# Expert tiles in two lists in order of need, with results gathered beside the last tiles of a mixture-of-experts kernel

### What is the reference?

```python
x = L0_attn_x                                    # 16 x 256 x 256, float32
x = x + 0.5 * ffn(layernorm(x), gate_up_proj, down_proj, router_w)
x = x + attn(layernorm(x), W_K, W_Q, W_V, W_O)   # 16 heads of 128, causal
x = x + 0.5 * ffn(layernorm(x), gate_up_proj, down_proj, router_w)

def ffn(h, gate_up_proj, down_proj, router_w):   # 4096 rows, 8 experts, hidden 176
    probs = softmax(h @ router_w.T)
    vals, idx = top_k(probs, 2)
    vals = vals / vals.sum(axis=-1, keepdims=True)
    # each row: sum over its 2 experts of vals * (silu(gate) * up @ down.T)
    ...
```

### What was edited?

The list of expert tiles is made in two parts, one of 24 tiles and one of 48 (`FIRST`, `LISTS`). An expert's region is cut at certain routing levels (`NEED_LEVELS`), and tiles are put in the order of these levels instead of the order of the experts. In the first layer the first list is made after three of four batches are routed, and its loads wait for the scatters of two batches; in the second layer its loads wait for the scatters of all groups but the last. A list goes through a DMA from one tile a partition to a row of one partition. The second list, and in the first layer the rows from which results are gathered (`result_rows`), are computed by VectorE between expert tiles. In the second layer the gathers of group g wait for the first `enough(g)` tiles stored, and the additions stand in the loop from tile 49 on; outputs are stored from tile 57 on. Batches of the first layer are normalised up to two ahead, and GpSimd computes three batches of `rstd` before the first scatter. Weights are loaded straight to the place of their low half and split there, without staging slots; those of Q and K are loaded during the first loop, and the expert weights of the second layer while the last heads run.

```diff
+FIRST = 24
+LISTS = (FIRST, MT - FIRST)
+LEVELS = G + 1
...
+NEED_LEVELS = (((range(1, 3),), (range(1, 5, 3),)),
+               ((range(4, 8, 3),), (range(4, 7, 2), range(7, 9))))
...
+def enough(g):
+
+    level = min(lv for lv in levels_of(1, 1) if lv > g)
+    return min(MT, max(FIRST + E, TILES * TOPK * level + E - 1))
...
+        def stored(engine, f, count):
+
+            for u in range(2):
+                n = f * MT // UNROLL + len(range(2 * u, count, UNROLL))
+                engine.wait_ge(s_y[u], 16 * n)
+
+        def scatter_part(r):
+
+            return 0 if r < 2 else 1 if r < RB + G - 1 else 2
...
+            def tile_list(f, ph):
+
+                sp.wait_ge(list_step, list_at(f, ph) + list_steps(f, ph))
+                i0, n = ph * FIRST, LISTS[ph]
+                for c, tab in enumerate((tab_row, tab_w)):
+                    sp.dma_start(tab[0:1, i0:i0 + n], list_i[0:n, ph, c:c + 1]).then_inc(s_list, 16)
...
             def ffn_tiles(f):
-                sp.wait_ge(table_step, TABLE_STEPS * f + END_STEP)
-                for e in range(E):
-                    end = sp.value_load(tab_end[0:1, e:e + 1], min_val=0, max_val=E * REGION - P)
-                    sp.dma_start(x_slots[bass.ds(end, P), :], mask[:, 0:D]).then_inc(s_zero, 16)
-                sp.wait_ge(table_step, TABLE_STEPS * (f + 1))
-                sp.wait_ge(s_zero, 16 * E * (f + 1))
-                sp.wait_ge(s_scatter, scattered(RB if f == 0 else RB + G))
-                sp.wait_ge(split_lo, E + f * (VO_CHUNKS + E))
-                def load(i, u):
-                    n = f * MT + i
-                    row = sp.value_load(tab_row[0:1, bass.ds(i, 1)], min_val=0, max_val=E * REGION - P)
-                    if not early(n, UNROLL):
-                        sp.wait_ge(xt_done, n - UNROLL + 1)
-                    sp.dma_start(xin[u], x_slots[bass.ds(row, P), :]).then_inc(s_xin[u], 16)
+                tile_list(f, 0)
+                sp.wait_ge(s_list, 32 * (2 * f + 1))
+                sp.wait_ge(*scattered(2 if f == 0 else RB + G - 1))
+                at = []
                 for i in range(MT):
-                    load(i, i % UNROLL)
+                    if i == FIRST:
+                        sp.wait_ge(s_list, 32 * (2 * f + 2))
+                        sp.wait_ge(s_zero, 16 * E * (f + 1) + 16)
+                        sp.wait_ge(*scattered(RB if f == 0 else RB + G))
+                    if i % UNROLL == 0:
+                        at += rows_of(i)
+                    load_rows(f, i, at[i])
+                    if i == 4:
+                        sp.wait_ge(end_done, f + 1)
+                    if 4 <= i < 4 + E:
+                        zero_end(i - 4)
+                    if i == 16:
+                        tile_list(f, 1)
+                    if f == 0 and 6 <= i < 6 + 2 * QK_CHUNKS and i % 2 == 0:
+                        load_qk(i // 2 - 3)
+                    if f == 1 and i >= OUT_AT and (i - OUT_AT) % 5 == 0:
+                        store_out((i - OUT_AT) // 5)
...
+            sp.wait_ge(y_done, MT)
             for c in range(VO_CHUNKS):
+                load_vo(c)
+            for c in range(E):
+                sp.wait_ge(k_done, (G - 1) * NH + min(NH, -(-FFN_CHUNK * (c + 1) // (2 * KT * DH))))
+                if c >= 6:
+                    sp.wait_ge(wo_done, 2 * ((G - 1) * NH + 4))
+                load_ffn(1, c)
+            sp.wait_ge(s_done, 2 * G * NH)
...
+                step(v.tensor_scalar(hit[:, 0:w + 1], upto[:, 31:32 + w], place, None, ALU.is_le))
+                step(v.tensor_tensor(one, hit[:, 0:w], hit[:, 1:w + 1], ALU.subtract))
...
+            def result_rows(f, g):
+
+                step = stepper(rows_step, 5 * (f * G + g), [0])
+                t0, j = g * TILES, E * spans(f)
+                w = area[:, 2752:3392] if f else area[:, 3776:4224]
+                slots, less = w[:, 0:2 * TILES], w[:, 2 * TILES:4 * TILES]
+                big = w[:, 4 * TILES:4 * TILES + 2 * TILES * j].rearrange("p (t j) -> p t j", j=j)
+                mid = lambda i: spans_at[f][:, i, 0:j].unsqueeze(1).to_broadcast([P, 2 * TILES, j])
+                two = lambda a: a.rearrange("p (s t) -> p s t", s=2)
+                step(v.tensor_copy(two(slots), slot_u[:, :, t0:t0 + TILES]))
+                step(v.tensor_tensor(big, slots.unsqueeze(2).to_broadcast([P, 2 * TILES, j]), mid(0), ALU.is_ge))
+                step(v.tensor_tensor(big, big, mid(2), ALU.mult))
+                step(v.tensor_reduce(less, big, AX.X, ALU.add))
+                step(v.tensor_tensor(row_u[:, :, t0:t0 + TILES], two(slots), two(less), ALU.add))
 
...
+                    if f == 0 and i in (1, 3, 5):
+                        (list_need, list_prefix, list_out)[i // 2](0, 1)
+                    if f == 0 and 8 <= i < 8 + 3 * G and i % 3 == 2:
+                        result_rows(0, (i - 8) // 3)
+                    if f == 1 and i < 4 * G and i % 4 == 3:
+                        result_rows(1, i // 4)
+                    if f == 1 and i >= ADD_AT and (i - ADD_AT) % 5 < 4:
+                        add_tile((i - ADD_AT) // 5, (i - ADD_AT) % 5)
...
+            def add_tile(g, t):
+
+                if t == 0:
+                    dve.wait_ge(s_got_tail[g % 2], 128 * (g // 2 + 1))
+                    passed()
+                at = 2 * TILES * (G + g) + 2 * t
+                for c in range(2):
+                    add_rows(g, t, c, got_tail[g % 2][2 * t + c])
+                    if c == 0:
+                        dve.wait_ge(add_step, at + 1)
                         passed()
...
+            batch_stats(0)
+            batch_norm(0)
+            batch_stats(1)
+            batch_stats(2)
+            batch_norm(1)
+            batch_route(0)
+            batch_norm(2)
+            batch_stats(3)
+            batch_route(1)
+            batch_norm(3)
+            batch_route(2)
+            list_need(0, 0)
+            list_prefix(0, 0)
+            list_out(0, 0)
+            batch_route(3)
+            ends_out(0)
+            split(0, FFN_AT[0], FFN_CHUNK, range(E))
...
+            ends_out(1)
+            split(E + VO_CHUNKS, FFN_AT[1], FFN_CHUNK, range(3, 6))
+            for ph in range(2):
+                list_need(1, ph)
+                list_prefix(1, ph)
+                list_out(1, ph)
+            split(E + VO_CHUNKS, FFN_AT[1], FFN_CHUNK, range(6, E))
             ffn_tiles(1)
...
-            pool.wait_ge(s_scatter, scattered(RB))
-            pool.wait_ge(split_lo, E)
-            with pool.Fori(0, QK_CHUNKS) as c:
-                cs = bass.ds(c * QK_CHUNK, QK_CHUNK)
-                p.dma_start(raw_qk[0], qk_w[:, cs]).then_inc(s_rawqk, 16)
-                pool.wait_ge(s_rawqk, 16 * (c + 1))
-                p.tensor_copy(qk[:, 0, cs], raw_qk[0]).then_inc(qk_hi, 1)
+            pool.wait_ge(*scattered(RB))
+            pool.wait_ge(s_rawqk, 16 * QK_CHUNKS)
+            for c in range(QK_CHUNKS):
+                cs = slice(c * QK_CHUNK, (c + 1) * QK_CHUNK)
+                p.tensor_copy(wall[0][:, cs], plain[1][:, cs]).then_inc(qk_hi, 1)
                 pool.wait_ge(qk_hi, c + 1)
-                p.tensor_tensor(qk[:, 1, cs], raw_qk[0], f32(qk[:, 0, cs]), ALU.subtract).then_inc(qk_lo, 1)
-                pool.wait_ge(qk_lo, c + 1)
-            for i in range(2):
-                pool.wait_ge(s_y[i], 16 * QUADS)
+                p.tensor_tensor(wall[1][:, cs], plain[1][:, cs], f32(wall[0][:, cs]), ALU.subtract).then_inc(qk_lo, 1)
+            stored(pool, 0, MT)
+            pool.wait_ge(rows_step, 5 * G)
...
+            pool.wait_ge(rows_step, 10 * G)
+            for g in range(G):
+                stored(pool, 1, enough(g))
+                if g >= 2:
                     pool.wait_ge(add_step, 2 * TILES * (G + g - 1))
                 pool.sem_inc(pool_passed, 1)
+                gather(g, range(TILES), got_tail[g % 2], s_got_tail[g % 2])
```

More of the change, by code:

```diff
@@ L85, in route_steps, with levels_of, spans, prefix_steps @@
     return before_rank(nt) + 6
+def levels_of(f, ph):
+    return [lv for part in NEED_LEVELS[f][ph] for lv in part]
+SPANS = max(len(levels_of(f, 0)) + len(levels_of(f, 1)) for f in range(2))
+def spans(f):
+    return len(levels_of(f, 0)) + len(levels_of(f, 1))
+def prefix_steps(f, ph):
+    return (len(levels_of(f, ph)) * E - 1).bit_length()
+def need_steps(f, ph):
+    return (10, 6)[ph] + len(NEED_LEVELS[f][ph])
+def list_steps(f, ph):
+    return need_steps(f, ph) + prefix_steps(f, ph) + (16, 13)[ph]
+def list_at(f, ph):
+    return sum(list_steps(i // 2, i % 2) for i in range(2 * f + ph))
+def enough(g):
+    level = min(lv for lv in levels_of(1, 1) if lv > g)
+    return min(MT, max(FIRST + E, TILES * TOPK * level + E - 1))
 def la_pair(m):
@@ L182, in macaron @@
         pt_sb = area[:, 3840:4224]
[L184 to L188, removed]
+        zhi, zlo = (wall[i][:, VO_AT + VO_COLS:VO_AT + VO_COLS + GT] for i in range(2))
+        at = VO_AT + VO_COLS + GT
```

(145 more changed lines are left out.)

340 lines of the change are left out of this document (135 added, 205 removed).

### Where does the old version spend its time?

The page is one execution under the profiler, slowest core; times in us unless marked ns, Lnnn a source line. Parts: engine busy times, 40 slices in busy tenths (PEclk is TensorE's granted clock), DMA queues, the critical chain, the costliest instruction groups (busy, mean ns, idle before and its releaser), DMA issues.

```text
span 1821.2 us, 32799 instructions
## 1 busy us (share of the span) xinstructions
PE 1544.3 (85%) x10304; PEld 1421.8 (78%) x10304; DVE 1023.5 (56%) x3416; ACT 775.8 (43%) x2213; POOL 564.0 (31%) x836
## 2 busy tenths in 40 slices
PE   4419993999999999999999999999999995499900
PEld 4419993889888888888988988888898994499900
DVE  4636665455556556555555555655555554766623
ACT  1305554444444444444444444444444443255500
POOL 2764102222232332332333234233232232100076
PEclk9999996999999999999999999999999997699955
DMA  4436444000000000000000000000000002444344
GB/s 159 161 132 186 136 125 147 13 13 1 1 24 7 18 18 8 24 13 13 19 12 19 7 19 24 1 24 13 12 18 7 1 13 94 132 126 123 113 133 144
DMA packets 68851, 102.62 MB, mean 56 GB/s; under 512 B 8913, under 2 KB 56401, under 8 KB 68689
## 3 DMA queue, kind: packets, MB, share of 16 engines
q1 hardware_dynamic: 35664, 43.90, 8.0%
q0 software_dynamic: 13440, 37.77, 6.5%
q10 hardware_dynamic: 19584, 18.88, 3.0%
HBM read 58.57 MB, written 41.94 MB: 55 GB/s over the span
## 4 chain that ended last, share of the span: by engine, by line
PE 61%; DVE 7%; POOL 7%; issue 5%; ACT 2%; DMA 1%; DVEq 0%; POOLq 0%; SPq 0%; ACTq 0%
PE bank L334 13%; PE bank L336 13%; PE bank L335 13%; PE bank L470 5%; PE bank L488 5%; PE bank L477 4%; POOL area L1162 3%; PE bank L469 3%; PE bank L489 2%; POOL area L1177 2%; POOL stage_plain L1162 2%; ACT area L686 1%; PE bank L347 1%; PE bank L381 1%; DVE area L990 1%
## 5 line engine op out<-in xcount | busy, mean ns | idle before, releaser
L1177 POOL TENSOR_TENSOR area<-area,rsum 128x128 f32<-128x128 f32 (+1 forms) x512 | 249.0, 507 | 769.5 <-DVE rsum L996 769.3
L596 ACT ACTIVATE area<-bank 128x512 f32<-128x512 f32 (+1 forms) x528 | 283.1, 538 | 436.6 <-PE bank L336 226.8
L334 PE MATMUL bank<-stage_w,xhi 128*128 128x256 f32 (+2 forms) x1088 | 354.4, 326 | 0.7 <-DVE xlo L924 0.7
L686 ACT ACTIVATE area<-area,nmax 128x128 f32<-128x128 f32 (+1 forms) x512 | 228.0, 447 | 259.3 <-DVE nmax L990 259.1
L1002 DVE COPY area<-bank 128x384 f32<-128x384 f32 x256 | 142.6, 557 | 324.4 <-PE bank L477 323.8
L336 PE MATMUL bank<-stage_w,xlo 128*128 128x256 f32 (+2 forms) x1088 | 320.2, 294 | 0.0
L335 PE MATMUL bank<-stage_w,xhi 128*128 128x256 f32 (+2 forms) x1088 | 319.6, 294 | 0.0
L990 DVE CUSTOM_DVE_ANT_0 area<-bank,mask 128x128 f32<-128x128 f32 (+1 forms) x512 | 162.9, 356 | 139.1 <-PE bank L470 136.4
L334 PE MATMUL bank<-xhi,qk 128*128 128x512 f32 x512 | 213.2, 416 | 8.5 <-DVE xlo L973 5.8
L334 PEld LDWEIGHTS bank<-stage_w,xhi 128*128 128x128 f32 (+1 forms) x1088 | 207.9, 191 | 2.8 <-issue 2.7
L335 PEld LDWEIGHTS bank<-stage_w,xhi 128*128 128x128 f32 (+1 forms) x1088 | 208.8, 192 | 0.0
(11 more groups left out here) (112 smaller groups left out, 2810.2 us busy)
## 6 DMA issues: line engine op xcount, KB each, us to landing
area<-x_slots SPq DMA_DIRECT2D x144, 128.0 KB, 2.2
y_rows<-area ACTq DMA_DIRECT2D x72, 256.0 KB, 2.9
area<-ffn_w_dram SPq DMA_DIRECT2D x16, 608.0 KB, 5.9
resid<-x_dram SPq DMA_DIRECT2D x8, 512.0 KB, 7.1
area<-qk_w_dram POOLq DMA_DIRECT2D x8, 512.0 KB, 3.9
area<-vo_w_dram SPq DMA_DIRECT2D x8, 512.0 KB, 4.5
out_dram<-resid SPq DMA_DIRECT2D x8, 512.0 KB, 3.2
x_slots<-mask SPq DMA_DIRECT2D x16, 128.0 KB, 1.8
```

Source lines behind the costliest of these rows:

```text
L334: mm(out_, a_hi, b_hi, start=start, stop=False, **kw)
L596: copy = lambda o, i: nc.scalar.activation(o, i, ACT.Copy)
L686: nc.scalar.activation(prob[b][:, cs], prob[b][:, cs], ACT.Exp, bias=nmax[:, b, i:i + 1], scale=-1.0, accum_out=psum_e[:, b, i:i + 1]).the ...
L1177: p.tensor_tensor(prob[b][:, cs], prob[b][:, cs], rsum[:, b, i:i + 1].to_broadcast([P, w]), ALU.mult).then_inc(norm_done, 1)
```

### How fast was the old version?

| | before |
|---|---|
| time, median of 3 (range) | 1823.73 us (1822.52 to 1824.13) |
| profiled execution, its time | 1823.08 us |
| profiled execution, its span | 1821.2 us |
| mean granted clock, share of full speed | 0.952 |
| TensorE busy | 1544.3 us, 85% |
| VectorE busy | 1023.5 us, 56% |
| ScalarE busy | 775.8 us, 43% |
| GpSimd busy | 564.0 us, 31% |
| mean DMA rate | 56 GB/s |

### What was expected?

It took TensorE's near-idle prologue, pre-second-loop stretch and tail as the time to win, paid back in VectorE's expert loops: 1823.7 - 40 - 7 - 62 - 1 + 19 = 1733 us, stated as 1734, range 1714 to 1760 us.

### Faster or slower?

The edit saved 4.3% of the run time.

| | before | after |
|---|---|---|
| time, median (range) | 1823.56 us (1822.52 to 1824.13, 4 runs) | 1744.36 us (1743.02 to 1745.1, 4 runs) |
| ratio, 95% interval | | 0.9567 (0.9555 to 0.9579) |
| span of the profiled execution | 1821.2 us | 1743.3 us |
| mean granted clock | 0.952 | 0.963 |
| TensorE, VectorE busy | 1544.3, 1023.5 us | 1556.7, 1047.1 us |

The change makes the kernel 79.2 us (4.3%) faster. Hardly any work is gone: busy times rise for three of the four engines, GpSimd's falls by 3.5 us, and the gain is in what runs at the same time. The busy tenths of the page after (40 slices of 43.6 us, where the page before has 45.5) show it at the right end: GpSimd's 7 now stands under a 9 of TensorE, and only its last 5 under a 2; before, its 7 and 6 stood under zeros.

The account below looks back on a forecast made before the run.

Parts of the forecast that it names:

- Prologue: Before the first expert loop: with half the scatters needed, VectorE becomes the gate, first tile at 90 us, 40 us gained.
- Between attention and the second loop: Stretch before the second expert loop: earlier weights open the gate near 1564 us, two lists cost about the tables, 7 us gained.
- Tail: After the second loop: most gathers move beside the loop, two groups and the ending stay, 31 us for 93, 62 gained.
- the ending: Last part of the tail, about 10 us that follow the last gather, forecast to stay.
- Second loop: Second expert loop: result rows, second list and additions overflow VectorE's room, 10 us lost, DMA competition included.
- 0.7 us of room a tile: Expert loop: VectorE busy 1.4 of about 2.15 us a tile, the rest free for inserted work.
- First loop: First expert loop: result rows (about 2 us, sixteen times) and second list overflow VectorE's room, 9 us lost, DMA competition included.
- From the first loop to attention: Stretch after the first expert loop: perhaps 1 us gained.
- The way to a slower kernel that was named: Both loops: VectorE chains and crowded DMA queues stretch 144 tiles by 0.8 us, 115 against 110 gained, 1829 us; slower: 0.02.

### Why was the prediction right in direction and size, and where a term was not?

The main cause of the measured gain of 79.2 us (1823.56 to 1744.36) is that GpSimd's indirect transfers, which TensorE had to sit out, now run beside the expert loops. Two runs show it. With gathers and additions of the second layer put back behind its loop, and nothing else, the kernel took 1805.24 us: 60.9 of the 79.2 us. With the first list made to wait for all 64 scatters, and nothing else, it took 1781.62 us: 37.3 us. Their sum, 98 us, is more than the gain, because the work that VectorE now does between expert tiles, most of which both of these runs keep, gives part of it back: the two loops are 21.7 and 12.9 us longer than before. The forecast was 1734 us, with a range of 1714 to 1760.

**Prologue: 40 us forecast, 44.8 measured.** The step was that VectorE, not the scatters, would open the loop, at 90 us. The engine was right. The 32 scatters needed had ended by about 79 us, and the first rows were loaded from 81.23 us on; TensorE's last wait in the prologue is for the weight splits, which end at 84.48 us, and the first tile was turned at 85.27 us. The 4.8 us between are the sum's error on the length of VectorE's work. With all 64 scatters waited for, the first tile came at 123.86 us, so 38.6 of the 44.8 us are the shorter wait; the other 6.2 us go with scatters that end 3.9 us earlier than before and a first tile that follows them more closely. The forecast also read the stretch wrongly where it says that TensorE does nearly nothing in the prologue: before the change it was busy for 43.88 of the 130.10 us, and what the change removed is the wait of 41.35 us at the end.

```profile
85.27 1.11 PE L474 MATMUL bank<-ident,area 128*128 128x128 f32 x4 [13.50 <-DVE wall_lo L876]
```

**Between attention and the second loop: 7 us forecast, 7.6 measured.** As forecast, the last weight splits on VectorE, behind both lists, open the loop. A part that the forecast did not name is the loads of the first rows: before, they waited for the splits, and the first tile followed the last split by 2.92 us; now they are issued at 1537.04 us, and it follows by 0.75. The rest, what the earlier weights and what the two lists are worth, was not tried apart (timeline after):

```profile
1539.12 2.76 DVE L876 TENSOR_TENSOR wall_lo<-lo_plain,wall_hi 128x1216 fp32r<-128x1216 f32 x2
1542.63 1.08 PE L474 MATMUL bank<-ident,area 128*128 128x128 f32 x4 [21.35 <-DVE wall_lo L876]
```

**Tail: 62 us forecast, 62.2 measured.** The forecast counted the groups that cannot be gathered before the loop's end, since each buffer is free only after additions that stand at fixed tiles: two groups, 20 us, and the ending. The last 16 of the 64 gathers started behind the last store. Most gathers stand 1.25 us apart beside the loop, as they did alone, and the last one starts 20.3 us after that store (before, the last one started 83 us after it). One part of the step was wrong and did no harm: that four groups are gathered before tile 49. There are two buffers, and the first addition comes at tile 49; the first gather waits for 40 stored tiles and starts at 1647.82 us, and 11 of the 64 had started when the additions began, at 1661.01 us. The count of two groups left still came out, because the buffer of the seventh group is free only when the additions of the fifth end, at 1712.10 us, 0.5 us before the last store. That complete results are there at tile 40 rests on the order by levels, which no run took away (timeline after):

```profile
1647.82 0.99 POOL L1328 DMA_INDIRECT hi_plain<-y_rows,row_u  x1 [112.39 <-DMA y_rows<-area]
...
1661.01 0.47 DVE L1110 SCALAR_TENSOR_TENSOR resid<-hi_plain,weight,resid 128x256 f32<-128x256 f32 x1
...
1710.99 1.11 DVE L1110 SCALAR_TENSOR_TENSOR resid<-hi_plain,weight,resid 128x256 f32<-128x256 f32 x2
...
1732.88 0.95 POOL L1328 DMA_INDIRECT lo_plain<-y_rows,row_u  x1 [0.30 <-issue]
```

**Second loop: 10 us lost forecast, 12.9 measured.** The mechanism, a VectorE with 0.7 us of room a tile into which 2 us chains are put, was right. Eight row computations cost 1.1 to 1.3 us each. The additions, which I had thought to overflow the room, cost 3.0 us together with the gathers and output stores beside them: by so much the loop was shorter in the run that put all three behind it.

**First loop: 9 us lost forecast, 21.7 measured. This is the step that failed.** It priced the result rows by VectorE's own time, "about 2 us, sixteen times", wherever they stand. Two of the eight of the first layer ran while GpSimd split the Q and K weights, and took 5.4 and 6.0 us in place of 1.7: a 128x256 multiplication of two SBUF operands took 2.45 in place of 0.42 us, as long as the GpSimd subtraction beside it (2.40 us). TensorE waited 4.04 and 4.53 us for the rows, and behind each wait it worked for 5 us and more at a granted clock of 0.50, the level of 1.2 GHz (from 137 to 143 and from 151 to 156 us). With GpSimd's split begun after the last of them, and nothing else, the kernel took 1731.54 us, 12.8 us less; with one of the two meetings removed by moving the rows, 1737.48 us, 6.9 us less. Without the meetings the first loop loses about 8 us (165.4 us in place of 157.4), close to the 9 of the forecast. The crowding of the DMA engines by scatters that I had put into this term was worth 1.8 us by the run that waits for all scatters, although their mean busy share was 0.99 from 110 to 125 us.

The Trainium skill has the rule, in SBUF — State Buffer, section "Who interferes with whom": "A DVE instruction with two SBUF inputs contends with a GpSimd instruction that reads SBUF", while a reduction, and an instruction with at most one SBUF input outside the 2-port modes, don't. The trace agrees: 0.42 to 2.45 us for the first kind, 0.42 us both times for the reduction, and no slow pair where the split ran beside the plain loop. The chain's cast has one SBUF input and was longer too, 0.72 and 1.39 us in place of 0.16; in which mode it ran no trace shows. By that rule the hazard could be read from the diff: before, the split stood beside a loop whose VectorE instructions each have a PSUM input; the change puts the first instructions with two SBUF inputs there.

**From the first loop to attention: 1 us gained forecast, 2.9 lost measured.** The sign was wrong. The loads of the V and output weights no longer wait for the stores of the expert results, and eight of them are issued in 4.24 us, together with the last store; before they took 18.00 us. The first gather waits for that store and starts 5.5 us after it was issued, against 2.9 us before:

```profile
264.37 4.24 SPq L339 DMA_DIRECT2D lo_plain<-vo_w_dram  x8
...
269.84 1.88 POOL L1328 DMA_INDIRECT hi_plain<-y_rows,row_u  x1 [113.61 <-DMA y_rows<-area]
```

That the store lands late because 4 MB of loads share the DMA engines with it is argued from these rows and was not tried.

The errors that made the forecast too low are 12.7 us in the first loop, 3.9 between it and attention and 2.9 in the second loop, 19.5 us. The other way went 4.8 us in the prologue and 1.6 us in all between attention and the second loop, in the tail and in attention. That leaves 13.1 us between the profiled executions; the medians lie 1.3 us further apart than those, the terms add up to 1732.7 and not 1734, and so 1734 was 10.4 us too low. The way to a slower kernel that was named, each of the 144 tiles longer by 0.8 us, did not come: the two loops lost 34.6 us, 0.24 us a tile.

### What carries over to other kernels?

Where an engine of its own (here GpSimd's indirect transfers, mostly 1.25 us apart alone and beside the loop) makes the long stretches in which TensorE idles, order the work by need so that part of the results or inputs is complete early: 61 and 37 us came from not waiting for the last of them in two places, with 3.0 and 1.8 us of crowding already paid. When small VectorE work is slipped into a tight loop, check each instruction for two SBUF inputs and ask what GpSimd does in those microseconds; the same row computation cost the loop 0.7 us alone and over 6 us beside a GpSimd split, and one wait that put the split behind the row computations gave 12.8 us back. Price a slipped-in chain against the room per tile (here 0.7 us), and add to a long stall what TensorE's clock costs after it.

### What did the runs show of the hardware that was not expected?

Beside a stream of GpSimd instructions, VectorE's two instructions of 128x256 with two SBUF inputs took 1.20 and 2.45 us in both meetings, in place of 0.42, while GpSimd's subtractions stayed at 2.36 to 2.40 us and its copies at 1.03 to 1.04, but for one of 1.23 in each meeting: here VectorE paid nearly all. Small instructions paid as well: a cast of 128x8 took 0.72 and 1.39 us in place of 0.16. A stall of 4 to 5 us of TensorE cost nearly as much again through its granted clock: of the 13.6 us between the spans with and without the two meetings, 7.6 us are waits and about 6 a longer busy time for the same matmuls. DMA engines at a mean busy share of 0.99, at 355 GB/s from 110 to 125 us (windows view of the kernel after), left the loop at 102 matmuls in 15 us, where a plain stretch has some 116, and part of what is missing is row computations; the loop that ran without scatters beside it was only 1.8 us shorter in all.

```profile
110.00:125.00 15.00, 13.99 (x102) 12.90 (x101) 11.91 (x36) 7.83 (x25) 7.33 (x8) 1.00 0.99 355
```
